# First group's query and key stacks selected by TensorE; layer-0 probabilities turned unnormalised, with the inverse sums applied at the output; a new order of steps

### Which function is being tuned?

```python
q = _split_heads(query @ wq_k + wq_b, H)
k = _split_heads(key_in @ wk_k + wk_b, H)
v = _split_heads(value @ wv_k + wv_b, H)
logits = jnp.einsum('bhqd,bhkd->bhqk', q, k) / jnp.sqrt(jnp.asarray(dh, q.dtype))
logits = logits + neg[:, None, :, :]
attn = jax.nn.softmax(logits, axis=-1)
attn = attn * group_prob[:, None, :, :]
out = jnp.einsum('bhqk,bhkd->bhqd', attn, v)
```

### What was edited?

In the first group only, the stacks are made on the chip: selecting matrices of zeros and ones, which VectorE builds from the identity in the (not yet used) buffers of layer 1's probabilities, pick the rows of the three parts. For each of four places, six products of 512 columns fill two banks, which ScalarE and VectorE copy into the stacks. Groups 1 to 3 still send their parts over memory.

In all groups, the probabilities are turned as the exponential leaves them. `group_prob` is turned once a group by four TensorE transposes, and VectorE multiplies by it on the way out of PSUM. The inverse sums are taken for a whole part of the sequences (the first group has four parts, the others one), spread to 128 columns, turned by TensorE, copied by ScalarE and multiplied into the summed values. GpSimd has no part in layer 0's weighting any more. All stamps are new, and a few of VectorE's waits behind its own last instruction are gone or replaced by a drain.

```diff
@@ TensorE @@
+                elif s in ("k_place", "q_place"):
+                    n = s == "k_place"
+                    if k == 0:
+                        split = (a_q_split, a_k_split)[n]
+                        pe.wait_ge(split.sem, split.at(g))
+                        pe.wait_ge(sel_made, 1)
+                    for side in range(2):
+                        free("first", g, s, 2 * k + side)
+                    for part in range(3):
+                        for side in range(2):
+                            rows = of(side, 64)
+                            last = mm(bank_a(g, s, 2 * k + side)[:, :], selectors[n][part][rows, of(PLACED[k])],
+                                      qk_3[n][rows, part, :], start=part == 0, stop=part == 2)
+                    placed[n].on(last)
+                elif s == "gp_turn":
+                    free("first", g, "gpT")
+                    pe.wait_ge(gp_in.sem, gp_in.at(g, 16))
+                    gp_turned.on(turn(bank_a(g, "gpT"), gp))
+                elif s == "spread":
+                    free("first", g, "inv", k)
+                    pe.wait_ge(a_inverse.sem, a_inverse.at(g, k + 1))
+                    for j in in_part(g, k):
+                        last = nc.tensor.transpose(bank_a(g, "inv", k)[:, of(j)],
+                                                   a_inv[:, j, :, :].rearrange("p h d -> p (h d)"), ident[:, :])
+                    a_spread.on(last)
...
                 elif kind == "T":
-                    made, count = weighted(g, u)
-                    pe.wait_ge(made.sem, count)
-                    a_gturned.on(turn(dst, a_g[u % 2]))
+                    pe.wait_ge(a_exp.sem, a_exp.at(g, u + 1))
+                    a_pturned.on(turn(dst, a_p[u % 2]))
@@ ScalarE @@
-                elif s == "T_in":
-                    act.wait_ge(a_gturned.sem, a_gturned.at(g, k + 1))
-                    if g or k >= 2:
-                        act.wait_ge(a_summed.sem, a_summed.at(g, k - 1))
-                    a_gT_in.on(nc.scalar.copy(a_gT[k % 2][:, :], bank_a(g, "T", k)[:, :]))
+                elif s in ("k_place_in", "q_place_in"):
+                    n = s == "k_place_in"
+                    act.wait_ge(placed[n].sem, placed[n].at(g, k + 1))
+                    place_in_act[n].on(nc.scalar.copy(stacks[n][:, PLACED[k], :], bank_a(g, s[:-3], 2 * k)[:, :]))
@@ GpSimd @@
-            def weigh(g, u):
-
-                p, total = a_p[u % 2], a_sum[:, u % 4, :]
-                pool.wait_ge(a_inverse.sem, a_inverse.at(g, u + 1))
-                a_shared.on(nc.gpsimd.tensor_tensor(p[:, :, :], p[:, :, :], spread(total, P), ALU.mult))
...
@@ VectorE @@
-                for n in range(HG):
-                    last = stt(a_g[u % 2][:, n, :], a_p[u % 2][:, n, :], a_sum[:, u % 4, n:n + 1], gp[:, u // NHG, :],
-                               ALU.mult, ALU.mult)
-                a_odd.on(last)
+            def turned_in_a(g, u):
+
+                wait(g, a_pturned, u + 1)
+                if u == 0:
+                    wait(g, gp_copied)
                 if g or u >= 2:
+                    wait(g, a_summed, u - 1)
+                j = u // NHG
+                a_gT_in.on(tt(tiles(a_gT[u % 2][:, :]), tiles(bank_a(g, "T", u)[:, :]),
+                              gpT[:, j:j + 1, :].to_broadcast([P, HG, P]), ALU.mult))
...
+                    then(v.reciprocal(a_sum[:, some, :], a_sum[:, some, :]))
+                    a_inverse.on(v.tensor_copy(a_inv[:, some, :, :], spread(a_sum[:, some, :], D0)))
+                elif s == "gather":
+                    wait(g, a_summed, part(g, k).stop * NHG)
+                    wait(g, a_spread_in, k + 1)
+                    some = columns_of(g, k)
+                    a_av.on(tt(av_t[:, some], values_a(g, k)[:, some], av_t[:, some], ALU.mult))
```

More of the change, by code:

```diff
@@ L43 @@
 TERMS = len(Q_PARTS)
+PLACES = H // 4
+PLACED = (0, 2, 1, 3)
 PARTS = (4, 1, 1, 1)
@@ L90 @@
 IN_PAIRS = [step + side for step in ("max", "exp", "inverse", "share", "T", "T_in") for side in "01"]
[L93 to L96, removed]
+ROUND = ((1, 0, ((-80.83, "w_high"), (-79.11, "bias"), (-78.13, "selectors"), (-71.49, "load_ffn"),
+         (-67, "first_rounds"), (-1.62, "bias_rows"), (82.52, "bias_in"), (85.45, "f_sums"), (86.99, "w_low"),
+         (87.12, "f_total"), (90.21, "ternary"), (184.91, "load_downs"),)), (ROUNDS, 7.826, ((63.97, "keep"),
+         (65.66, "high"), (71.97, "low"),)),)
@@ L114 @@
+    ((1, 0, ((-49.58, "q_go"), (-42.71, "k_go"), (-22.71, "x_stats"), (-6.48, "x_root"), (-1.33, "k"),
+      (0.52, "k_bias"), (3.18, "x_norm"), (7.04, "x_turn"), (11.3, "x_copy"), (11.47, "q"), (13.66, "k_split"),
+      (14.81, "q_bias"), (22.23, "hide"), (30.8, "q_split"), (39.15, "v"), (57.9, "v_out"), (232.484, "k_come"),
+      (261.42, "q_come"),)), ((PLACES, 0, 0, 0), 1.173, ((-5.56, "k_place_in"), (0.05, "k_place"),
+      (8.97, "q_place_in"), (19.02, "q_place"),)),),
 )
 ATTEND = (
-    ((UNITS0, 2.397, ((-0.55, "S"), (-0.23, "max"), (0.162, "exp"), (0.74, "weigh"), (2.02, "inverse"),
-      (2.58, "product"), (5.02, "T_in"), (5.622, "T"), (7.89, "O"),)), (1, 0, ((-5.54, "next_inputs"),
-      (52.984, "next_gp"),)),),
@@ L119 @@
[L119 to L125, removed]
+    ((UNITS0, 2.161, ((-1.54, "S"), (-0.99, "exp"), (0.05, "max"), (1.62, "T"), (3.004, "T_in"), (5.55, "O"),)), (1,
+      0, ((-8.29, "next_inputs"), (-8.19, "next_gp"), (-4.15, "gp_copy"), (-2.04, "gp_turn"),)), (PARTS, 8.939,
+      ((10.52, "inverse"), (14.214, "spread_in"), (14.924, "spread"),)),),
@@ new lines @@
+    ((UNITS0, 3.723, ((-0.893, "S"), (-0.47, "exp"), (-0.28, "max"), (4.415, "T"), (5.915, "T_in"), (9.17, "O"),)),
+      (1, 0, ((-47.66, "next_inputs"), (-17.66, "gp_copy"), (-14.55, "gp_turn"), (31.76, "next_gp"),)), (PARTS, 7.535,
+      ((58.14, "inverse"), (59.43, "spread_in"), (59.7, "spread"),)),),
+    ((UNITS0, 3.389, ((3.27, "S"), (3.59, "max"), (6.25, "exp"), (8.093, "T"), (9.791, "T_in"), (11.076, "O"),)), (1,
+      0, ((-57.037, "next_inputs"), (-21.91, "gp_turn"), (-18.54, "gp_copy"), (196.583, "next_gp"),)), (PARTS, 48.2,
+      ((58.64, "inverse"), (60.93, "spread"), (65.23, "spread_in"),)),),
@@ L126 @@
+    ((UNITS0, 3.378, ((1.481, "S"), (3.46, "max"), (5.94, "exp"), (6.419, "T"), (7.498, "T_in"), (9.769, "O"),)), (1,
+      0, ((-60.68, "next_gp"), (-52.27, "next_inputs"), (-15.16, "gp_turn"), (-12.43, "gp_copy"),)), (PARTS, 17.377,
+      ((61.15, "spread"), (61.83, "inverse"), (66.68, "spread_in"),)),),
 )
 FFN = (
-    ((PARTS, 11.73, ((-2.948, "gather"), (1.06, "wo_out"), (2.11, "q_stats"), (2.571, "wo"), (2.92, "q_root"),
-      (4.2, "quantise"), (6.636, "q_copy"), (8.409, "q_turn"),)), (GB, 12.11, ((7.35, "tanh"), (8.46, "up"),
-      (9.71, "gated"), (10.04, "requant"), (14.49, "h_copy"), (14.55, "h_turn"), (16.29, "out"), (17.576, "down"),)),),
@@ L131 @@
[L131 to L136, removed]
@@ new lines @@
+    ((PARTS, 7.478, ((-11.98, "q_root"), (-4.11, "gather"), (-2.15, "wo"), (-1.27, "wo_out"), (0.85, "q_stats"),
+      (5.23, "q_copy"), (6.2, "quantise"), (7.79, "q_turn"),)), (GB, 9.371, ((7.58, "tanh"), (7.95, "up"),
+      (10.73, "gated"), (11.34, "requant"), (14.52, "h_turn"), (15.52, "h_copy"), (17.14, "down"), (17.19, "out"),)),),
+    ((PARTS, 12.322, ((-38.35, "gather"), (-25.9, "wo"), (-21.14, "wo_out"), (-19.35, "q_stats"), (-12.09, "q_root"),
+      (-3.45, "quantise"), (-1.15, "q_turn"), (-0.66, "q_copy"),)), (GB, 11.223, ((9.41, "up"), (10.8, "tanh"),
+      (13.49, "gated"), (14.78, "requant"), (17.4, "h_turn"), (18.76, "h_copy"), (19.65, "down"), (21.35, "out"),)),),
@@ L140 @@
+    ((PARTS, 11.801, ((-6.87, "gather"), (-6.38, "wo"), (-1.7, "wo_out"), (-1.67, "q_stats"), (4.51, "quantise"),
+      (10.26, "q_turn"), (12.36, "q_root"), (14.99, "q_copy"),)), (GB, 13.832, ((10.85, "up"), (16.36, "gated"),
+      (18.69, "tanh"), (21.29, "requant"), (21.74, "h_turn"), (23.9, "down"), (26.71, "out"), (28.37, "h_copy"),)),),
 )
 CONTEXT = (
-    ((1, 0, ((-44.73, "c_high"), (-15.52, "c_low"),)), (PARTS, 13.377, ((-3.54, "n1_root"), (-1.22, "n2_root"),
-      (-0.13, "n1"), (0.748, "n2"), (2.35, "n3"), (3.63, "t_high"), (4.41, "t_low"), (6.1, "t_turn"),)), (2 * GB,
-      1.066, ((22.7, "v_in"), (23.9, "V"),)),),
@@ L154 @@
+    ((1, 0, ((-86209.12, "c_high"), (-15501.07, "c_low"),)), (PARTS, 0.75, ((-286.84, "n1_root"), (-150.88, "n1"),
+      (-25.79, "n2"), (6.1, "n3"), (34.29, "t_low"), (36.92, "t_turn"), (75.15, "t_high"), (303.84, "n2_root"),)), (2
+      * GB, 5.599, ((-32.54, "V"), (38.059, "v_in"),)),),
 )
 CHUNK = (
-    ((1, 0, ((18.75, "next_context"),)), (C1, 8.474, ((-7.329, "query"), (-6.9, "Q"), (-5.4, "K"), (-4.43, "key"),
[3 rows of a table removed]
-    ((1, 0, ((-492.77, "next_context"),)), (C1, 7.872, ((-247.666, "attn_chunk"), (-4.06, "K"), (-3.674, "Q"),
[3 rows of a table removed]
@@ new lines @@
+    ((1, 0, ((-5.29, "x3"), (5.83, "x3_high"), (6.21, "x3_turn"), (6.67, "x3_norm"), (12.06, "x3_low"),
```

(123 more changed lines are left out.)

147 lines of the change are left out of this document (58 added, 89 removed), and 30 rows, old and new, of tables (CHUNK, SECOND_STARTS).

### Where does the old version spend its time?

One profiled execution on the slowest core, in us unless ns is written; L12 is line 12 of the kernel. 1 busy time (PEld: TensorE's weight loads), 2 busy tenths in 40 slices (PEclk: granted clock), 3 DMA queues, 4 the chain that ended last, 5 costly groups with the idle time before them and its releaser, 6 DMA issues.

```text
span 714.8 us, 13027 instructions
## 1 busy us (share of the span) xinstructions
PE 559.8 (78%) x4219; PEld 410.8 (57%) x4232; DVE 468.6 (66%) x1267; ACT 388.4 (54%) x1405; POOL 248.5 (35%) x225
## 2 busy tenths in 40 slices
PE   3067655689984779987887389998887689997887
PEld 2024333356763456755765256776666568887676
DVE  5558998565668877876446779676664674444544
ACT  2156643499972356665656156763777456563221
POOL 0033321244441245642322036552222134553064
PEclk9688966799997899999989679999999899999799
DMA  9774369310037424214360023232111033232262
GB/s 281 174 249 158 101 189 247 95 31 17 3 104 172 98 82 136 76 60 142 110 118 16 1 75 104 76 105 59 32 31 30 0 95 117 79 112 62 61 193 55
DMA packets 67954, 70.48 MB, mean 99 GB/s; under 512 B 3632, under 2 KB 50992, under 8 KB 67888
## 3 DMA queue, kind: packets, MB, share of 16 engines
q1 hardware_dynamic: 67600, 68.86, 34.4%
q10 hardware_dynamic: 288, 0.79, 0.4%
HBM read 53.84 MB, written 15.79 MB: 97 GB/s over the span
## 4 chain that ended last, share of the span: by engine, by line
PE 43%; DVE 25%; ACT 10%; issue 7%; POOL 6%; DMA 6%; DVEq 1%; SPq 1%; another core or an unknown queue 0%; POOLq 0%; ACTq 0%
PE bank L892 7%; PE bank L677 6%; PE bank L668 5%; PE bank L670 4%; PE bank L669 4%; ACT b_p L923 4%; PE bank L765 4%; ACT a_p L923 3%; POOL b_p L1059 3%; PE bank L784 3%; PE bank L794 2%; DMA w_slot<-chunks_in_parts 2%; PE bank L714 2%; DVE a_nm L1240 2%; PE bank L733 2%
## 5 line engine op out<-in xcount | busy, mean ns | idle before, releaser
L923 ACT ACTIVATE a_p<-bank,a_nm 128x128 f32<-128x128 f32 x256 | 91.0, 375 | 65.8 <-DVE a_nm L1240 65.3
L1059 POOL TENSOR_TENSOR b_p<-b_p,b_sum 128x512 f32<-128x512 f32 x64 | 66.3, 1042 | 161.9 <-DVE b_sum L1218 161.8
L1080 POOL TENSOR_TENSOR work<-work 128x512 f32<-128x512 f32 x64 | 82.3, 1293 | 98.4 <-DMA work<-combine_rows 50.5
L923 ACT ACTIVATE b_p<-bank,b_nm 128x128 f32<-128x128 f32 x256 | 90.6, 388 | 30.7 <-DVE b_nm L1244 30.6
L668 PE MATMUL bank<-b_t_hi,w_slot 128*128 128x512 f32 x160 | 75.8, 473 | 7.5 <-ACT b_p L923 4.1
L892 PE MATMUL bank<-downs,work 128*128 128x128 f32 x512 | 69.9, 280 | 3.1 <-POOL work L1080 3.1
L892 PEld LDWEIGHTS bank<-downs,work 128*128 128x128 f32 x512 | 63.6, 191 | 10.8 <-POOL work L1080 4.8
L1244 DVE TENSOR_REDUCE b_nm<-bank 128x4 f32<-128x512 f32 x64 | 42.0, 687 | 42.3 <-PE bank L765 41.7
L1240 DVE TENSOR_REDUCE a_nm<-bank 128x4 f32<-128x512 f32 x64 | 43.6, 681 | 35.5 <-PE bank L714 35.4
L1065 POOL TENSOR_TENSOR a_p<-a_p,a_sum 128x512 f32<-128x512 f32 x32 | 33.3, 1040 | 96.2 <-DVE a_sum L1218 87.8
L670 PE MATMUL bank<-b_t_hi,w_slot 128*128 128x512 f32 x160 | 65.5, 409 | 0.0
(11 more groups left out here) (193 smaller groups left out, 1227.8 us busy)
## 6 DMA issues: line engine op xcount, KB each, us to landing
w_slot<-chunks_in_parts SPq DMA_DIRECT2D x96, 256.0 KB, 4.8
work<-combine_rows SPq DMA_DIRECT2D x32, 256.0 KB, 5.4
chunks_in_parts<-w_slot SPq DMA_DIRECT2D x8, 768.0 KB, 4.4
k_st<-k_stacked SPq DMA_DIRECT2D x8, 512.0 KB, 6.9
q_st<-q_stacked SPq DMA_DIRECT2D x8, 512.0 KB, 7.1
qk<-chunks_dram SPq DMA_DIRECT2D x8, 384.0 KB, 6.7
k_stacked<-k SPq DMA_DIRECT2D x8, 384.0 KB, 3.3
q_stacked<-q SPq DMA_DIRECT2D x8, 384.0 KB, 4.5
```

The source lines that it names most:

```text
L923: last = nc.scalar.activation(p[:, n, :], src[:, of(n)], ACT.Exp, bias=nm[:, n:n + 1], accum_out=total[:, n:n + 1])
L1059: b_shared.on(nc.gpsimd.tensor_tensor(p[:, :, :], p[:, :, :], spread(b_sum[:, h % 4, :], P), ALU.mult))
L1080: b_mixed.on(nc.gpsimd.tensor_tensor(hf[n % 4], hf[n % 4], c_b[e % 2], ALU.mult))
```

### What were the times without the change?

| what | value |
|---|---|
| median of 3 runs | 718.98 us |
| the profiled execution: its time, its span | 716.73 us, 714.8 us |
| TensorE, VectorE, ScalarE, GpSimd busy | 559.8, 468.6, 388.4, 248.5 us |
| mean granted TensorE clock | 0.909 |
| chain of waits, share of the span: TensorE, VectorE, ScalarE | 43%, 25%, 10% |
| GpSimd's first multiplication (L1065), its second (L1073) | 32 of 1040 ns, 32 of 1274 ns (median) |
| VectorE's weighting products (L1234) | 128 of 346 ns (median) |

### What was expected?

The prediction took the kernel to be bound early by the first group's query transfers, later by work spread over all engines, TensorE and ScalarE ahead. It summed 719 - 9 - 7 + 3 = 706 us, range 695 to 716.

### Did it help?

Change in run time: -3.7%.

The kernel after took 693.16 us (median of 4 runs, 691.79 to 695.2) against 719.79 us of the kernel before on the same chips: a ratio of 0.9626, 95% interval 0.9601 to 0.9651. That is 26.6 us less, where 13 us were forecast. The profiled execution has a span of 690.1 us (before: 714.8).

The account below looks back on a forecast made before the run.

Parts of the forecast that it names:

- Both transfers leave the path, the first scores come 8 to 10 us earlier: Start of the first group's attention: without the two query transfers, first scores at 27 to 30 us instead of 37.59.
- Twelve selecting products: After the query split, near 22 us: twelve products of 512 columns before the first scores, about 0.5 us each, 3 to 6 us.
- The copies: Copies of the selected query stacks before the first scores: 1.5 us on the path.
- I expect most of it to last: 9 us.: Of the 8 to 10 us gained at the first scores, 9 us were expected to remain in the kernel's time.
- the engines have slack: Behind the start: engines were said to have slack to use the earlier first scores, so most of the gain lasts, 9 us.
- I count 7 us for this over the kernel: Whole kernel: 7 us less from ScalarE's 64 dropped copies, GpSimd's dropped multiplications and a shorter latency from exponential to turn.
- 3 us for the turns: Cost of the 32 new turns on TensorE: 3 us counted on the path, out of 9 us of work.
- TensorE and ScalarE ahead in the later part of the kernel: Later part: work spread over all engines, these two ahead; ScalarE busy 45.94 of the 50 us from 150 us on.
- VectorE's load stays even: VectorE: 64 multiplications out of PSUM, some 680 ns each, 43 us, replace 128 products of 0.35 us, 45 us.
- 32 new turns, 9 us of work: TensorE: 32 added turns of 291 ns, 9 us of work, 3 us of it counted on the path.
- The rival: All four groups: new order makes TensorE wait for VectorE, 0.2 us per unit, 64 units; about 724 us; slower given 0.07.

### Why was the prediction wrong?

**The main cause.** The kernel went from 719.8 to 693.2 us because two things together keep TensorE supplied: the first group's stacks made on the chip, and the new arithmetic in an order of steps that was made for it. TensorE stands idle 31.9 us less (155.0 to 123.1 us), while its own work grows by 7.2 us. Each of the two is worth more with the other. Making the stacks on the chip, and nothing else, brought the old kernel from 720.46 to 715.05 us; with the stacks alone sent over memory again, the new kernel took 15.2 us more (693.16 to 708.39). The new arithmetic with its order gave 12.1 us without the stacks on the chip (720.46 to 708.39), and 21.9 us on top of them (715.05 to 693.16). Within this second part the order decides. The same instructions in the old order, with the new steps put in by hand, took 743.91 us. That is 50.7 us more than in the new order, and 28.9 us more than the old arithmetic took in the old order with the stacks made on the chip. What it is in the order that does it was not found: the first 115 us and the rest share the loss about evenly (21.9 and 26.0 us came back when one of them was put in the new order). The few waits of VectorE that the diff drops were not tested by themselves; the slow 743.91 us kernel is without them too.

**Both transfers leave the path, the first scores come 8 to 10 us earlier.** Right, and somewhat short: 11.6 us in the kernel after (39.0 to 27.4 us), 7.9 us with only the stacks made on the chip, in the old order. Two terms inside it were off, and they nearly cancel. Twelve selecting products were given 3 to 6 us; all 24 of the queries took 2.77 us. The forecast had read two products with 1.01 us between them as 0.5 us each, but at the low clock there the second began 0.38 us after the first and the next product 0.43 us after that; and the selecting products run in pairs, a pair every 0.216 us. The copies were given 1.5 us; VectorE's eight copies took 4.8 us of the chain, and two pieces of the weight rounds 0.87 us each besides.

**"I expect most of it to last: 9 us."** This term was mis-sized in both directions, since it was given one value for every order. With the old arithmetic in the old order only 5.4 us last. VectorE is busy 41.34 of the 50 us from 25 us on (32.41 with the stacks over memory), and the first group's stage gets longer, from 52.2 to 57.3 us. With the new arithmetic in the new order VectorE takes the freed time, 47.25 of 50 us, and making the stacks on the chip is worth 15.2 us. The forecast's sentence that the engines have slack was true; how much of it they use differs between the two.

**"I count 7 us for this over the kernel", less 3 us for the turns.** This is the step that failed. It gave the new arithmetic a net gain of 4 us from the relief of engines (ScalarE's copies, GpSimd's multiplications, a shorter way from exponential to turn), and the new order of steps nothing at all in the sum. The measured counterpart, arithmetic and order together, is 12.1 us with the stacks over memory and 21.9 us with the stacks made on the chip; the arithmetic without the new order was a loss of 28.9 us (715.05 to 743.91). The forecast had put TensorE and ScalarE ahead in the later part of the kernel, as they are in the stretch from 150 to 200 us. Over the whole kernel before, VectorE was busier (468.6 us and 25% of the chain of waits) than ScalarE (388.4 us and 10%), and the change takes no load off VectorE. The relief did little where the forecast looked for it: from 150 to 200 us ScalarE's work fell from 45.94 to 38.61 us and TensorE stayed at 48.9 of 50 us, as it had been full before. The gain came from stretches in which TensorE had waited: from 125 to 600 us its work rose from 391.6 to 415.1 us. The arithmetic alone does not do that: with the new arithmetic and the old order it was 388.5 us. With the order changed only behind the first 115 us, it was 407.1 us, and the kernel 26.0 us faster than all in the old order. Nor is it shown that the order alone would: the old arithmetic, put into the new order, took 880.83 us.

**VectorE's load stays even.** Right: 468.6 to 471.5 us, with 64 multiplications of 685 ns for 128 products of 346 ns. ScalarE loses the 64 copies of 604 ns, 38.7 us, but gets other copies in return: its work fell by 24.9 us.

**32 new turns, 9 us of work.** They are there, 32 of them, and took 5.5 us (16 of 280 ns and 16 of 282 ns by mean, busy time 2.5 and 3.0 us, as they overlap). TensorE's whole work rose by 7.2 us. What they cost on the path was not measured by itself; TensorE has 123 us without work in this kernel.

**The rival, VectorE as the engine that TensorE waits for in every unit, 724 us.** This wait came neither in the new order nor in the old one. In the kernel after TensorE waited for VectorE's new multiplication once, 2.4 us. The same instructions in the old order gave a kernel slower than the rival's, 743.9 us, but not by its mechanism: TensorE waited for the multiplication four times, 4.6 us in all. In the first group the wait ran the other way, VectorE for TensorE (6.9 us for scores, 6.2 us for turns and 6.3 us for sums between 30 and 120 us), and TensorE waited for ScalarE's exponentials (17.9 us between 25 and 120 us, 9.4 in the kernel after). The rival was right in one thing: it took the new order of steps as something that can turn the gain into a loss. The sum of the forecast had no term for it.

The Trainium skill's page "Perfetto Trace Analysis" says under "Optimization Strategies" that the aim is to keep the matmul engine highly used and to work on the engines that block the critical path when it idles. The traces of the two kernels agree: TensorE's idle time fell from 155.0 to 123.1 us while its work grew, and the kernel got faster. Idle time is not the whole account, though. The same instructions in the old order left TensorE idle 156.4 us, about as long as in the kernel before, and that execution was 27.6 us longer than the one before: TensorE's work took 586.0 us there, at a mean granted clock of 0.893 (559.8 us at 0.909 before).

### What carries over to other kernels?

In a kernel whose engines each run a fixed list of steps, a change of arithmetic and the order of the steps are one change: here the same instructions took 693 us in one order and 744 us in another, and the old arithmetic took 715 us in its own. So give the order a term of its own in the forecast, with a wide range. Its upper bound is the idle time of the busiest engine in the stretches where it waits for others; the loads that are taken off another engine gave little in the stretch where TensorE was full already. A transfer taken off the start was kept to the end here only in the kernel in which VectorE, scarce right behind it, used the freed time (47.25 of 50 us busy). So look at how full that engine is behind the gap before you count the gain as kept.

### What was not expected of the hardware?

The 24 selecting products of the queries, 512 columns each on 64 rows, had records of 0.376 us each and took 2.77 us together. The products come in pairs, one on the upper and one on the lower 64 rows, into two banks. The two of a pair begin within 0.02 us of each other, and a pair begins every 0.216 us (the first at 23.36, the twelfth at 25.73 us). Products of the same width on all 128 rows right behind them also begin every 0.216 us (26.65, 26.86 and 27.08 us). So the two of a pair run side by side, and a pair takes no longer than one product on all rows. A record of 0.376 us is longer than this interval, as the records overlap: the count times the record is not the time taken, and of a short group the last record's tail is counted in (two products, 0.59 us). The Trainium skill's page "TensorEngine Tiling (Array Packing)", under "Key Properties", says that different tiles of the array can load weights and multiply in parallel; the trace agrees.

Idle time at the start went with a lower TensorE clock as well. In the kernel before TensorE stood idle for 13 us ahead of the first scores, and its granted clock between 25 and 50 us was 0.64; in the kernel after it was 0.86. Over the 16 us of the transfers in the kernel before, from 22 to 38 us, TensorE was busy 0.99 us and the clock was 0.51, the lower one of its two levels (1.2 and 2.4 GHz) for nearly all of it. The first products of 512 columns behind that idle time began 0.38 and 0.43 us apart, not 0.216 us. The stretch from 22 to 38 us:

```profile
22.00:38.00 16.00, 0.99 (x4) 0.66 (x5) 7.60 (x19) 0.00 (x0) 0.00 (x0) 0.51 0.95 220
```
